# Behind attention: the first feed-forward layer on three token tiles and then on the last, a projection moved into attention, results taken by ScalarE, the last group staggered

## Chip, cores and metric

The kernel runs on the eight cores of one Trainium2 chip. Each core computes 2048 of the 16384 tokens with the same program, and no core waits for another. The metric is the time of the whole execution on the device in microseconds (us), that of the slowest core. TensorE multiplies matrices into PSUM (eight banks of 512 float32 columns in each of 128 partitions), VectorE, ScalarE and GpSimd work on PSUM or SBUF, and SyncE issues most transfers.

## The reference

One post-norm transformer layer, with full (not masked) attention. The reshape of `(B, L, 1024)` to `(B * 16, 64, L)` makes each block of 64 consecutive tokens a head of its own, with 1024 keys and queries of 64 numbers.

```python
def attn(x, Wq, bq, Wk, bk, Wv, bv, Wo, bo):          # x: (2, 8192, 1024)
    Q = (x @ Wq + bq) / sqrt(1024); K = x @ Wk + bk; V = x @ Wv + bv
    Qr = transpose(Q.reshape(B * 16, 64, L), (0, 2, 1))
    w = softmax(matmul(Qr, K.reshape(B * 16, 64, L)), axis=-1)
    a = matmul(w, transpose(V.reshape(B * 16, 64, L), (0, 2, 1))).reshape(B, L, 1024)
    return a @ Wo + bo

def ffn(x, W1, b1, W2, b2):                           # quantize: to -1, 0, 1 by the mean of |W|
    h = relu(einsum('bsd,fd->bsf', x, quantize(W1)) + b1)
    return einsum('bsf,df->bsd', h, quantize(W2)) + b2

x = layernorm(x + attn(x, ...))
x = layernorm(x + ffn(x, ...))
```

`layernorm` subtracts the mean and divides by the standard deviation of the 1024 numbers of a token, with no weights.

## The kernel before

**Tiling.** A core's 2048 tokens are four blocks (`NB`) of 512, a block is four token tiles of 128 (t = 0 to 3) and eight head pairs (`NP`). Attention runs over 32 head pairs of 64 steps each, 2048 steps (`TOTAL`). In a step TensorE makes two score matmuls into `psS` (L737, L741), ScalarE takes their exponentials, 1024 columns in one operation (L796), and TensorE multiplies them with the values into `psO` (L760), some steps later. All else that TensorE does is cut into groups, listed in `GROUPS`: projections ("k", "q", "v"), the output projection of a token tile ("o"), 16 groups of the first feed-forward layer for a block ("f1": two of the 32 slices of the hidden numbers for 512 tokens), and 4 groups of the second layer ("f2": 512 output columns for two token tiles). Groups of `PRO` run ahead of attention, groups of `ATT` fill the slots that attention leaves free (L671, as pairs of 64-row matmuls), and groups of `TAIL` run behind it, whole (`whole_group`, L716).

**Order.** `plan()` deals out the slots of each step between value matmuls and fillers by a budget per step and by due times; `FILL_AT` says in which steps a group stands. VectorE, GpSimd and SyncE have programs written in the order of the steps: at the step in which a group ends (`ENDS`), VectorE takes its result out of PSUM (`evacuate`), GpSimd computes the inverse standard deviation (`inverse_std`, L387 and L390) and adds b2 (`add_b2`, L378), SyncE issues the transfers that follow. For an "o" group VectorE adds the projection to `x1`, takes moments (L865, L872), normalises to `x1bf` in bf16 (L886) and in place (L889); SyncE transposes the tile with a DMA into `x1T` (`transpose_x1`, L525), the input of the first layer. Behind attention all engines run through `TAIL` in its order.

**Of the last block**, "o" of the first two tiles (`EARLY = 2`) are fillers in attention. `TAIL` is "o" of tiles 2 and 3, the 16 "f1", the four "f2". Tile 3 needs the last head pair: behind the last value matmul VectorE copies `psO` to `o_sb` (`take_sums`, L940), inverts the sums in eight pieces (L948) and divides (L954) into `A`. Groups of `TAIL` use three pairs of PSUM banks in turn (`bank`); a group waits until the group three places before is taken out. The result of an "f1" group is two times 128 x 512 numbers, to which VectorE adds b1 and takes the maximum with 0 (L840) into `hT`. The first "f2" group waits for all of them.

**Weights** of the two layers pass through `ring`, six buffers of 512 KB, a chunk for each "f1" group and eight for each "f2" group; SyncE loads chunk c as soon as chunk c - 6 has been used (`load_chunk`, L492 and L495).

**The end.** After the last "f2" group VectorE adds its two halves to `x1` (L847), takes the moments of tiles 2 and 3, GpSimd inverts, VectorE normalises both tiles (L897) and SyncE stores 512 KB for each (L530).

Of the kernel before, what the change touches and what calls it, by code (L numbers as in the profile page):

```python
# [8 lines left out]
AF = mybir.ActivationFunctionType  # L9
ALU = mybir.AluOpType  # L10
# [25 lines left out]
EARLY = 2  # L36
# [20 lines left out]
TAIL = ffn_groups(NB - 1, EARLY)  # L57
# [98 lines left out]


# [32 lines left out]
def chunk_group(c):  # L190

    h, i = c // 48, c % 48
    if i < 16:
        return GIDX["f1", h, i], True
    return GIDX["f2", h, (i - 16) // 8], (i - 16) % 8 == 7


def chunk_inc(c):

    return sum(1 for k in range(c + 1) if not chunk_group(k)[1])  # L200


CHUNK_INC = [chunk_inc(c) for c in range(48 * NB)]


def chunk_use(c, last):

    at, i = FILL_AT[chunk_group(c)[0]], c % 48
    return at[15 * last] if i < 16 else at[(i - 16) % 8 * 8 + 7 * last]
# [18 lines left out]
def build_nc():  # L228
# [74 lines left out]
    with ExitStack() as es:  # L303
# [24 lines left out]
        pS, pV, pF, pW, pX = sem("pS"), sem("pV"), sem("pF"), sem("pW"), sem("pX")  # L328

        aExp = sem("aExp")  # L330
# [17 lines left out]
        def _(e):  # L348
# [73 lines left out]
            for t in range(EARLY, 4):  # L422
                inverse_std(t, 1)
                add_b2(NB - 1, t)
            inverse_std(0, 2)
            inverse_std(2, 2)

        @blk.sync
        def _(e):
# [50 lines left out]
            def load_chunk(c):  # L480

                if c >= WR:
                    G, ends = chunk_group(c - WR)
# [6 lines left out]
                i = c % 48  # L490
# [3 lines left out]
                else:  # L494
                    e.dma_start(ring[c % WR][:, :], AP(wq2h, (i % 16) * 262144, [[2048, 128], [1, 2048]])  # L495
# [47 lines left out]
            for s in range(TOTAL):  # L543
# [26 lines left out]
                while chunk < 48 * NB:  # L570
                    if chunk >= WR:
                        G, ends = chunk_group(chunk - WR)
                        if G >= NATT:
                            break
# [9 lines left out]
            for t in range(EARLY, 4):  # L584
                transpose_x1(NB - 1, t)
            while chunk < 48 * NB:
                load_chunk(chunk)
                chunk += 1
            for t in range(4):
                store_y(NB - 1, t)  # L590
            for t in range(4):
                e.wait_ge(sY[t], 16 * NB)

        @blk.tensor
        def _(e):
            def group_wait(G, second):

                prev = bank(G)[1]
                if prev >= 0:
                    e.wait_ge(vEv, 2 * prev + 1 + second)  # L600
# [16 lines left out]
            def ffn1_operands(G, tile, kc, lo, hi):  # L617

                _, h, i = GROUPS[G]
                at = tile * 1024 + kc * 128  # L620
                return ring[(48 * h + i) % WR][lo:hi, at:at + 128], x1T[lo:hi, kc * 512:kc * 512 + 512]

            def ffn2_operands(G, tile, oc, lo, hi):

                _, h, i = GROUPS[G]
                c = 48 * h + 16 + 8 * i + oc // 4
# [4 lines left out]
                        "f1": ffn1_operands, "f2": ffn2_operands}  # L631
# [398 lines left out]
```

## Time and profile before

| What | Value |
|---|---|
| time, median of three runs | 2133.85 us (2133.65 to 2140.35) |
| the profiled execution | 2130.05 us |
| its span on the slowest core (core 6) | 2128.4 us |
| spans of the eight cores | 2119.4 to 2128.4 us |
| mean granted TensorE clock of the cores | 0.989 to 0.992 of full speed |
| ScalarE busy | 1887.0 us (89%) |
| VectorE busy | 813.3 us (38%) |

The profile is of one execution. A page of it sums up busy times; the trace behind it answers for any stretch what ran, what an engine waited for, and which chain of work ended last. Times in the rows count from the span's start. A busy time of TensorE is not TensorE at its peak: a matmul of 512 columns is listed with 376 to 380 ns, though the next starts after 216.

### The profile page before, as it was taken

The numbers are of one execution on the slowest core, as the hardware profiler recorded it, in microseconds if no ns is written. First come the engines' busy times: TensorE is split into PE (matmuls) and PEld (weight loads), VectorE is DVE, ScalarE is ACT, GpSimd is POOL, SyncE is SP. The second block draws the span as 40 slices with busy tenths as digits, with TensorE's granted clock in tenths as the row PEclk, the third lists the DMA queues.
The fourth block names the chain that finished last, engine by engine and source line by source line (L and its number), as shares of the span: only waits on it lengthen the run. The fifth ranks groups of instructions, "written<-read, shape, count | busy, mean of one in ns | idle before, by whom it ended". The sixth has DMA issues, their size and how long they took to land.

```text
span 2128.4 us, 42566 instructions; the slowest of 8 cores (2119.4 to 2128.4 us)
## 1 busy us (share of the span) xinstructions
PE 2035.8 (96%) x17744; PEld 965.7 (45%) x17744; DVE 813.3 (38%) x1018; ACT 1887.0 (89%) x2050; POOL 114.9 (5%) x116
## 2 busy tenths in 40 slices
PE   3999999999999999999999999999999999999698
PEld 1454444444445555444455454444355454444243
DVE  1354445555684455432432212224322321224432
ACT  0699989999999999999999999999999999999100
POOL 0000110000020000010200000102100000102100
PEclk9999999999999999999999999999999999999899
DMA  9865784555865557443311112423211112322157
GB/s 165 173 144 114 133 193 122 133 117 140 206 149 158 144 159 207 138 153 106 78 41 56 41 55 95 135 95 103 43 51 46 56 58 87 135 95 80 41 172 252
DMA packets 118414, 248.26 MB, mean 117 GB/s; under 512 B 51536, under 2 KB 51792, under 8 KB 117328
## 3 DMA queue, kind: packets, MB, share of 16 engines
q1 hardware_dynamic: 113760, 224.59, 38.9%
q0 software_dynamic: 4464, 20.97, 5.0%
q8 instruction: 140, 2.29, 0.4%
q14 instruction: 50, 0.41, 0.1%
HBM read 218.26 MB, written 35.65 MB: 119 GB/s over the span
## 4 chain that ended last, share of the span: by engine, by line
PE 77%; ACT 9%; DMA 5%; issue 4%; DVE 3%; POOL 1%; another core or an unknown queue 0%; SPq 0%; DVEq 0%; POOLq 0%
PE psO L760 33%; PE psF L671 21%; ACT PT L796 9%; PE psS L741 8%; PE psS L737 8%; PE psS L716 4%; PE psF L716 3%; DMA Wk_sb<-Wk 1%; DVE rec L948 1%; DMA grow<-gscr 1%; DMA gscr<-gacc 1%; DMA wq<-qout 1%; DMA Wch<-W 1%; DMA x<-x 1%; DVE x L837 0%
## 5 line engine op out<-in xcount | busy, mean ns | idle before, releaser
L796 ACT ACTIVATE PT<-psS 128x1024 bf16<-128x1024 f32 x2048 | 1885.5, 1060 | 90.3 <-PE psS L741 86.6
L760 PE MATMUL psO<-PT,V 64*128 64x512 bf16 x8192 | 1294.7, 377 | 3.3 <-DVE o_sb L941 2.3
L737 PE MATMUL psS<-Q,K 64*128 64x512 bf16 x2048 | 772.2, 377 | 17.4 <-ACT PT L796 14.1
L741 PE MATMUL psS<-Q,K 64*128 64x512 bf16 x2048 | 771.9, 377 | 0.0
L760 PEld LDWEIGHTS psO<-PT,V 64*128 64x128 bf16 x8192 | 436.7, 94 | 455.8 <-PE psO L760 95.5
L737 PEld LDWEIGHTS psS<-Q,K 64*128 64x128 bf16 x2048 | 191.0, 93 | 227.7 <-ACT PT L796 145.7
L671 PE MATMUL psF<-x1T,ring 64*128 64x512 bf16 x1536 | 269.9, 376 | 0.1
L671 PE MATMUL psF<-ring,hT 64*128 64x512 bf16 x1536 | 260.2, 376 | 2.3 <-DMA ring<-wq 1.8
L948 DVE RECIPROCAL rec<-o_sb 64x128 f32<-64x128 f32 x256 | 215.8, 903 | 4.6
L741 PEld LDWEIGHTS psS<-Q,K 64*128 64x128 bf16 x2048 | 191.1, 93 | 53.5 <-issue 1.3
L840 DVE TENSOR_SCALAR hT<-psF,b1c 128x512 bf16<-128x512 f32 x106 | 74.7, 746 | 331.6 <-PE psF L671 321.3
L940 DVE COPY o_sb<-psO 128x512 f32<-128x512 f32 x32 | 22.1, 691 | 347.7 <-PE psO L760 347.7
L671 PEld LDWEIGHTS psF<-x1T,ring 64*128 64x128 bf16 x1536 | 98.8, 94 | 76.8 <-issue 8.1
L671 PEld LDWEIGHTS psF<-ring,hT 64*128 64x128 bf16 x1536 | 79.8, 94 | 94.6 <-PE psF L671 9.9
L387 POOL TENSOR_SCALAR vareps<-mv 128x1 f32<-128x1 f32 (+1 forms) x24 | 5.4, 225 | 1623.3 <-DVE mv L872 1623.3
L925 DVE SCALAR_TENSOR_TENSOR qout<-Wch,thr,tq 128x1024 bf16<-128x1024 f32 x64 | 87.9, 1374 | 7.0 <-DVE tq L924 0.5
L847 DVE TENSOR_TENSOR x<-psF,x 128x512 f32<-128x512 f32 x28 | 18.0, 686 | 174.3 <-PE psF L671 148.5
L913 DVE TENSOR_REDUCE gcol<-Wch 128x1 f32<-128x1024 f32 x64 | 75.3, 1212 | 20.5 <-DMA Wch<-W 20.3
L671 PE MATMUL psF<-Wo_sb,A 64*128 64x512 bf16 x448 | 80.2, 381 | 3.0 <-DVE x L837 2.7
L671 PE MATMUL psF<-Wq_sb,xT 64*128 64x512 bf16 x480 | 81.5, 376 | 0.2 <-DVE stg L832 0.2
L671 PE MATMUL psF<-xT,Wv_sb 64*128 64x512 bf16 x384 | 73.3, 384 | 3.8 <-DVE stg L829 3.7
L954 DVE TENSOR_TENSOR A<-o_sb,rec 64x512 bf16<-64x512 f32 x64 | 67.2, 1050 | 4.3
(68 smaller groups left out, 768.2 us busy)
## 6 DMA issues: line engine op xcount, KB each, us to landing
ring<-wq SPq DMA_DIRECT2D x192, 512.0 KB, 3.8
Wch<-W SPq DMA_DIRECT2D x128, 512.0 KB, 6.8
wq<-qout SPq DMA_DIRECT2D x64, 256.0 KB, 6.8
Q<-qs SPq DMA_DIRECT2D x64, 128.0 KB, 4.3
x<-x POOLq DMA_DIRECT2D x16, 512.0 KB, 7.0
y<-x SPq DMA_DIRECT2D x16, 512.0 KB, 3.7
xT<-xT POOLq DMA_DIRECT2D x4, 1024.0 KB, 35.4
qs<-stg SPq DMA_DIRECT2D x32, 128.0 KB, 3.9
```

The costliest lines, as they stand in the source:

```text
L671: return e.matmul(out, st, mv_, start=first, stop=(k == n - 1), tile_position=(lo, 0))
L716: mm = e.matmul(out, st, mv_, start=(kc == 0), stop=(kc == n - 1))
L737: mm = e.matmul(psS[:, at:at + 512], K[0:64, g * 128:g * 128 + 128], Q[0:64, q:q + 512], start=True, stop=True, tile_position=(0, 0))
L741: e.matmul(psS[:, at + 512:at + 1024], K[64:128, g * 128:g * 128 + 128], Q[64:128, q:q + 512], start=True, stop=True, tile_position=(64, 0 ...
L760: return e.matmul(psO[:, half * 512:half * 512 + 512], V[lo:lo + 64, v:v + 128], PT[lo:lo + 64, at:at + 512], start=(g == 0 and first and ...
L796: e.activation(PT[:, (s % PTR) * 1024:(s % PTR) * 1024 + 1024], psS[:, (s % 2) * 1024:(s % 2) * 1024 + 1024], AF.Exp, scale=SOFT_SCALE)._w ...
L840: ins = e.tensor_scalar(hT[:, oc * 512:oc * 512 + 512], ps, b1c[:, oc:oc + 1], 0.0, ALU.add, ALU.max)
L913: e.reduce_sum(gcol[:, i:i + 1], Wch[:, c:c + 1024], AX.X, apply_absolute_value=True).then_inc(vPrep, 1)
L925: e.scalar_tensor_tensor(qout[:, q:q + 1024], Wch[:, c:c + 1024], thr[:, 2 * w:2 * w + 1], tq[:, :], ALU.is_gt, ALU.subtract).then_inc(vPr ...
L940: e.tensor_copy(o_sb[:, 0:512], psO[:, 0:512])
L948: e.reciprocal(rec[:, c:c + 1024 // RECS], o_sb[64:128, c:c + 1024 // RECS]).then_inc(vRec, 1)
L954: e.tensor_tensor(AP(A2, par * 64 * 4096 + (p % NP) * 64, [[4096, 64], [512, 8], [1, 64]]), AP(o_sb, par, [[1024, 64], [2, 8], [16, 64]]), ...
```

## The change

`EARLY` is 3: "o" of tile 2 is a filler in attention too. The first layer of the last block is split by tokens for its first eight chunks: "e1" groups multiply a chunk with tiles 0 to 2 (384 columns), "g1" groups multiply the same chunk, loaded again, with tile 3 (128 columns); the other eight chunks run on all four tiles as "f1". `TAIL` is now four "e1", "o" of tile 3, four "e1", eight "f1", eight "g1", four "f2". ScalarE takes the results of "e1", "f1" and "g1" (one activation with b1 as bias and Relu), counted by `aEv`; `TAKEN` counts a group's place for the engine that takes it. For the last head pair `take_sums` goes and inversion and division read `psO`. The last "f2" group runs in `last_group`: tile 2 two chunks ahead of tile 3, with an event `pT` of its own; VectorE takes each tile as it comes, and normalises and SyncE stores the halves of a tile apart.

```diff
-EARLY = 2
+EARLY = 3
...
-TAIL = ffn_groups(NB - 1, EARLY)
+E1 = 8
+TAIL = ([("e1", NB - 1, i) for i in range(E1 // 2)] + [("o", NB - 1, 3)]
+        + [("e1", NB - 1, i) for i in range(E1 // 2, E1)] + [("f1", NB - 1, i) for i in range(E1, 16)]
+        + [("g1", NB - 1, i) for i in range(E1)] + [("f2", NB - 1, i) for i in range(4)])
+HIDDEN = {"e1": (0, 384), "f1": (0, 512), "g1": (384, 512)}
...
+BY_ACT = {G for G in range(NATT, len(GROUPS)) if GROUPS[G][0] in HIDDEN}
+TAKEN = {G: 2 * sum(1 for k in range(G) if (k in BY_ACT) == (G in BY_ACT)) for G in range(len(GROUPS))}
...
+CHUNKS = [c for G, (kind, h, i) in enumerate(GROUPS)
+          for c in ([(G, i, True)] if kind in HIDDEN else
+                    [(G, 16 + (i % 2) * 8 + k, k == 7) for k in range(8)] if kind == "f2" else [])]
...
-            for t in range(EARLY, 4):
-                inverse_std(t, 1)
-                add_b2(NB - 1, t)
+            inverse_std(3, 1)
+            add_b2(NB - 1, 3)
             inverse_std(0, 2)
-            inverse_std(2, 2)
+            inverse_std(2, 1)
+            inverse_std(3, 1)
...
-            for t in range(EARLY, 4):
-                transpose_x1(NB - 1, t)
-            while chunk < 48 * NB:
+            while chunk < len(CHUNKS):
+                if CHUNKS[chunk][0] == GIDX["f1", NB - 1, E1 + 3]:
+                    transpose_x1(NB - 1, 3)
                 load_chunk(chunk)
                 chunk += 1
+            store_y(NB - 1, 0)
+            store_y(NB - 1, 1)
+            for t in (2, 3):
+                for half in range(2):
+                    e.wait_ge(vY, 4 * NB - 1 + (t - 2) * 2 + half)
+                    e.dma_start(AP(yh, ((NB - 1) * 512 + t * 128) * 1024 + half * 512, [[1024, 128], [1, 512]]),
+                                x1[:, t * 1024 + half * 512:t * 1024 + half * 512 + 512]).then_inc(sY[t], 16)
...
+            def last_group(G):
+
+                order = [(0, 0), (0, 1)] + [x for k in range(6) for x in ((0, k + 2), (1, k))] + [(1, 6), (1, 7)]
...
+            for G in range(NATT, len(GROUPS)):
+                if G in BY_ACT:
+                    kind, _, i = GROUPS[G]
+                    first, end = HIDDEN[kind]
+                    e.wait_ge(pF, G + 1)
+                    for tile, ps in enumerate(out_banks(G)):
+                        oc = 2 * i + tile
+                        e.activation(hT[:, oc * 512 + first:oc * 512 + end], ps[:, 0:end - first], AF.Relu,
+                                     bias=b1c[:, oc:oc + 1]).then_inc(aEv, 1)
...
+                last = p == NB * NP - 1
                 if k == 0:
-                    e.wait_ge(vO, p + 1)
+                    e.wait_ge(pV if last else vO, 64 * (p + 1) if last else p + 1)
...
+                sums = psO if last else o_sb
+                e.reciprocal(rec[:, c:c + 1024 // RECS], sums[64:128, c:c + 1024 // RECS]).then_inc(vRec, 1)
...
+            G = len(GROUPS) - 1
+            for t, ps, ready, count in ((2, out_banks(G)[0], pT, 1), (3, out_banks(G)[1], pF, G + 1)):
+                at = t * 1024 + 512
+                e.wait_ge(ready, count)
+                e.tensor_tensor(x1[:, at:at + 512], ps, x1[:, at:at + 512], ALU.add).then_inc(vEv, 1)
+                half_moments(G, t, 1)
+                moments((t,))
```

TensorE's queue directly behind the last value matmul, before: `Wo_sb` and `A` are the output projection ("o" of tiles 2 and 3), `x1T` and `ring` the first layer.

```order
L716 MATMUL psF<-Wo_sb,A_49 128x512 [waits vMul,vEv]
L716 MATMUL psF<-Wo_sb,A_49 128x512 [waits vEv]
L716 MATMUL psF<-Wo_sb,A_49 128x512 x14
L716 MATMUL psS<-Wo_sb,A_49 128x512 [waits vMul]
L716 MATMUL psS<-Wo_sb,A_49 128x512 x15
L716 MATMUL psS<-x1T,ring_79 128x512 [waits sX1T0,sX1T1,sRing0]
L716 MATMUL psS<-x1T,ring_79 128x512 x15
```

The same place after the change.

```order
L730 MATMUL psF<-x1T,ring_79 128x384 [waits sX1T0,sX1T1,sRing0,vEv]
L730 MATMUL psF<-x1T,ring_79 128x384 [waits vEv]
L730 MATMUL psF<-x1T,ring_79 128x384 x14
L730 MATMUL psS<-x1T,ring_80 128x384 [waits sRing1]
L730 MATMUL psS<-x1T,ring_80 128x384 x15
L730 MATMUL psS<-x1T,ring_81 128x384 [waits sRing2]
L730 MATMUL psS<-x1T,ring_81 128x384 x15
L730 MATMUL psF<-x1T,ring_82 128x384 [waits sRing3,aEv]
L730 MATMUL psF<-x1T,ring_82 128x384 [waits aEv]
L730 MATMUL psF<-x1T,ring_82 128x384 x14
L730 MATMUL psS<-Wo_sb,A_49 128x512 [waits vMul,aEv]
```

Four groups of the first layer on 384 columns now stand in front of tile 3's projection, which alone waits for the division (`vMul`); tile 2's projection stands in attention.

VectorE's last rows before: `x_50` is `x1`, `mv` the moments.

```order
L847 TENSOR_TENSOR x_50<-psF,x_50 128x512 [waits pF]
L847 TENSOR_TENSOR x_50<-psF,x_50 128x512
L865 BN_STATS stats<-x_50 128x6 [waits vEv] x2
L872 BN_AGGR mv<-stats 128x2 [waits vSt]
L872 BN_AGGR mv<-stats 128x2
L897 TENSOR_SCALAR x_50<-x_50,mv,rstd 128x1024 [waits vMv,gRstd]
L897 TENSOR_SCALAR x_50<-x_50,mv,rstd 128x1024 [waits gRstd]
```

And after.

```order
L1043 TENSOR_TENSOR x_50<-psS,x_50 128x512 [waits pT]
L907 BN_STATS stats<-x_50 128x6 [waits vEv]
L914 BN_AGGR mv<-stats 128x2 [waits vSt]
L1043 TENSOR_TENSOR x_50<-psS,x_50 128x512 [waits vMv,pF]
L907 BN_STATS stats<-x_50 128x6 [waits vEv]
L914 BN_AGGR mv<-stats 128x2 [waits vSt]
L1050 TENSOR_SCALAR x_50<-x_50,mv,rstd 128x512 [waits vMv,gRstd]
L1050 TENSOR_SCALAR x_50<-x_50,mv,rstd 128x512
L1050 TENSOR_SCALAR x_50<-x_50,mv,rstd 128x512 [waits gRstd]
L1050 TENSOR_SCALAR x_50<-x_50,mv,rstd 128x512
```

Tile 2's sum and moments moved in front of the wait for the last matmul (`pF`), to an event of their own (`pT`), and the normalisations work on halves.

## Rows read from the trace of the kernel before

**Rows 1.** The page: its first line, and the exponentials' group (busy, mean ns).

```profile
span 2128.4 us, 42566 instructions; the slowest of 8 cores (2119.4 to 2128.4 us)
...
L796 ACT ACTIVATE PT<-psS 128x1024 bf16<-128x1024 f32 x2048 | 1885.5, 1060 | 90.3 <-PE psS L741 86.6
```

**Rows 2.** The chain that ended last, behind attention: start us, us, what.

```profile
1979.39 1.06 PE psO L760 x8
...
1980.61 0.69 DVE o_sb L940
...
1982.01 6.64 DVE rec L948 x8
...
1989.77 1.00 DVE A L954
...
2001.59 2.74 DMA x1T<-x1bf
...
2004.58 5.06 PE psS L716 x16
2009.63 3.45 PE psF L716 x16
...
2061.54 1.42 DVE hT L840 x2
...
2063.32 13.97 PE psF L716 x64
```

**Rows 3.** Who waited for whom from 1980 on: us in total, times, longest.

```profile
PE psS L716 <- DMA x1T<-x1bf: 8.6, 1, 8.6
PE psS L716 <- DVE A L954: 6.9, 1, 6.9
...
PE psF L716 <- DVE hT L840: 1.9, 1, 1.9
```

**Rows 4.** Windows: us, busy (x) of PE, PEld, DVE, ACT, POOL, PEclk, DMA share, GB/s.

```profile
1990.00:1995.00 5.00, 4.08 (x13) 1.59 (x14) 3.53 (x7) 0.00 (x0) 0.79 (x2) 0.61 0.00 0
1995.00:2005.00 10.00, 1.41 (x7) 0.43 (x6) 5.79 (x9) 0.00 (x0) 5.47 (x4) 0.79 0.23 52
2005.00:2010.00 5.00, 5.00 (x19) 2.03 (x18) 0.26 (x1) 0.00 (x0) 0.00 (x0) 0.75 0.01 3
...
2070.00:2080.00 10.00, 10.00 (x48) 4.58 (x47) 2.48 (x4) 0.00 (x0) 0.00 (x0) 1.00 0.97 313
```

**Rows 5.** Timeline, 2118 to the end: VectorE and SyncE's queue.

```profile
2118.84 1.29 DVE L847 TENSOR_TENSOR x<-psF,x 128x512 f32<-128x512 f32 x2 [11.26 <-PE psF L716]
...
2121.42 0.28 DVE L872 BATCH_NORM_AGGREGATE mv<-stats 128x2 f32<-128x12 f32 x2
...
2123.12 1.53 DVE L897 TENSOR_SCALAR x<-x,mv,rstd 128x1024 f32<-128x1024 f32 x2 [1.42 <-POOL rstd L390]
2124.01 1.05 SPq L530 DMA_DIRECT2D y<-x  x2
```

**Rows 6.** Windows in attention's last stretch, with fillers and without.

```profile
1897.00:1930.90 33.90, 33.78 (x312) 14.60 (x310) 4.26 (x7) 33.90 (x38) 0.00 (x0) 1.00 0.24 78
...
1957.40:1970.10 12.70, 11.78 (x104) 4.39 (x100) 1.97 (x4) 12.70 (x16) 3.15 (x3) 1.00 0.10 22
1970.10:1977.40 7.30, 6.05 (x50) 2.00 (x48) 0.00 (x0) 7.30 (x10) 0.00 (x0) 1.00 0.00 0
```

**Rows 7.** Timeline, 1954 to 1965, VectorE and SyncE: token tile 1 behind its projection.

```profile
1955.05 1.29 DVE L837 TENSOR_TENSOR x<-psF,x 128x512 f32<-128x512 f32 x2 [4.09 <-PE psF L671]
...
1959.19 0.81 DVE L886 TENSOR_SCALAR x1bf<-x,mv,rstd 128x1024 bf16<-128x1024 f32 x1 [1.35 <-POOL rstd L390]
...
1960.08 1.23 SPq L525 DMA_TRANSPOSE x1T<-x1bf  x1
```

**Rows 8.** The tile ring, 2030 on: duration ns min/median/max of weight loads, and landings.

```profile
L716 PEld LDWEIGHTS psS<-x1T,ring x96: 97/98/98, 2033.4 to 2060.8; 128*128 128x128 bf16 x96
...
DMA to landing us min/median/max: 3.7/5.0/6.9
```

More of the change, by code:

```diff
@@ L187 @@
 QUANT_AT = {i - 64: s for s, i in PREP.items() if i >= 64}
[L190 to L203, printed above, removed]
+CHUNKS = [c for G, (kind, h, i) in enumerate(GROUPS)
+          for c in ([(G, i, True)] if kind in HIDDEN else
+                    [(G, 16 + (i % 2) * 8 + k, k == 7) for k in range(8)] if kind == "f2" else [])]
+CHUNK = {}
+for number, (G, _, _) in enumerate(CHUNKS):
+    CHUNK.setdefault(G, number)
+CHUNK_INC = [sum(1 for _, _, last in CHUNKS[:c + 1] if not last) for c in range(len(CHUNKS))]
 def chunk_use(c, last):
-    at, i = FILL_AT[chunk_group(c)[0]], c % 48
-    return at[15 * last] if i < 16 else at[(i - 16) % 8 * 8 + 7 * last]
+    at, i = FILL_AT[CHUNKS[c][0]], CHUNKS[c][1]
+    return at[15 * last] if i < 16 else at[i % 8 * 8 + 7 * last]
 assert all(QUANT_AT[2 * c + 1] + 10 < chunk_use(c, 0) for c in range(32))
@@ L482, in load_chunk @@
                 if c >= WR:
-                    G, ends = chunk_group(c - WR)
+                    G, _, ends = CHUNKS[c - WR]
                     if ends:
@@ L569, in _ @@
                         load_kv(h, ((s + STEPS) % HSTEPS - KV_AT) // 16)
[L570 removed]
+                while chunk < len(CHUNKS):
                     if chunk >= WR:
[L572 to L573 removed]
+                        if CHUNKS[chunk - WR][0] >= NATT:
                             break
@@ L583, in _ @@
                     chunk += 1
-            for t in range(EARLY, 4):
-                transpose_x1(NB - 1, t)
-            while chunk < 48 * NB:
+            while chunk < len(CHUNKS):
+                if CHUNKS[chunk][0] == GIDX["f1", NB - 1, E1 + 3]:
+                    transpose_x1(NB - 1, 3)
                 load_chunk(chunk)
                 chunk += 1
+            store_y(NB - 1, 0)
[5 more added lines that the diff above has]
+                                x1[:, t * 1024 + half * 512:t * 1024 + half * 512 + 512]).then_inc(sY[t], 16)
             for t in range(4):
-                store_y(NB - 1, t)
-            for t in range(4):
-                e.wait_ge(sY[t], 16 * NB)
+                e.wait_ge(sY[t], 16 * NB + (16 if t >= 2 else 0))
         @blk.tensor
@@ L599, in group_wait @@
                 if prev >= 0:
-                    e.wait_ge(vEv, 2 * prev + 1 + second)
+                    e.wait_ge(aEv if prev in BY_ACT else vEv, TAKEN[prev] + 1 + second)
             def proj_operands(G, tile, kc, lo, hi):
@@ L715, in whole_group @@
                         st, mv_ = OPERANDS[kind](G, tile, kc, 0, 128)
-                        mm = e.matmul(out, st, mv_, start=(kc == 0), stop=(kc == n - 1))
+                        first, end = HIDDEN.get(kind, (0, 512))
+                        mm = e.matmul(out[:, 0:end - first], st, mv_, start=(kc == 0), stop=(kc == n - 1))
                     if kc == n - 1:
@@ L719, in whole_group @@
                     elif kind == "f2" and kc % 4 == 3:
+                        mm.then_inc(pW, 1)
+            def last_group(G):
+                order = [(0, 0), (0, 1)] + [x for k in range(6) for x in ((0, k + 2), (1, k))] + [(1, 6), (1, 7)]
+                X, Y = out_banks(G)
+                group_inputs(G)
+                for tile, c in order:
+                    for oc in range(4 * c, 4 * c + 4):
+                        if tile == 0 and oc % 4 == 0:
+                            chunk_input(G, oc)
+                        if oc == 0:
+                            group_wait(G, tile)
+                        st, mv_ = ffn2_operands(G, tile, oc, 0, 128)
+                        mm = e.matmul(Y if tile else X, st, mv_, start=(oc == 0), stop=(oc == 31))
+                    if c == 7:
+                        mm.then_inc(pF if tile else pT, 1)
+                    elif tile == 1:
                         mm.then_inc(pW, 1)
@@ L785, in _ @@
                 pass
-            for G in range(NATT, len(GROUPS)):
+            for G in range(NATT, len(GROUPS) - 1):
                 whole_group(G)
+            last_group(len(GROUPS) - 1)
         @blk.scalar
@@ L859, in half_moments @@
             def half_moments(G, t, half):
-                e.wait_ge(vEv, 2 * G + 1 + (half if GROUPS[G][0] == "o" else t % 2))
+                e.wait_ge(vEv, TAKEN[G] + 1 + (half if GROUPS[G][0] == "o" else t % 2))
                 if half == 0 and moved[0] > 0:
```

48 lines of the change are left out of this document (28 added, 20 removed).

## Prediction

> **What bounds the kernel now.** I read the mean clock and spans first, then the chain of waits from the end backwards, then the list of waits and the windows of the last 150 us, because the change touches only the end of the program. All times are of core 6, the slowest. Its span is 2128.4 us; the profiled execution took 2130.05 us, so 1.65 us lie outside the span [rows 1]. That execution is 3.8 us under the median of the runs shown (2133.85); I work out a difference within the span and take it from the median.
>
> Up to the end of attention ScalarE's exponentials set the pace: 2048 of them, 1885.5 us busy [rows 1]. The last value matmul ends at 1980.45 (1979.39 + 1.06). From there to the end, 147.95 us, the chain is one thread [rows 2]. VectorE copies the sums (from 1980.61), inverts them (1982.01, 6.64 us) and divides (until 1990.77); only then can TensorE project token tile 3. Tile 2's projection also stands here, though its inputs are older. Tile 3 is normalised and transposed (2001.59 + 2.74), and at 2004.58 the first layer starts for all four tiles at once. It is TensorE alone until 2061.5; then one evacuation (1.42 us) stands between the layers, and the second layer runs from 2063.32 to 2118.74. The reader is to see three holes in TensorE's row: 6.9, 8.6 and 1.9 us [rows 3]. The long holes cost twice: the granted clock is 0.61, 0.79 and 0.75 in the stretches around them against 1.00 later [rows 4], that is, TensorE fell to 1.2 GHz while idle, so the first group after the second hole took 5.06 us where the next took 3.45 [rows 2]; I count the same 1.6 us for the projection behind the first. Behind the last matmul there remain 9.7 us of sums, moments, normalisation and store [rows 5].
>
> **The change part by part.** Let A be the end of the last value matmul.
>
> *Tile 2 projected inside attention.* 16 slots of two matmuls go into steps 2025 to 2035 of 2048. Is there room? Between 1957.4 and 1977.4 TensorE issues 104 + 50 = 154 matmuls in 20.0 us; with 32 more it is 186, or 9.3 per us. In the filled stretch before, it issues 312 in 33.9 us, 9.2 per us, and ScalarE is busy for all 33.90 us [rows 6]. So the filling hides under the exponentials: I take A + 0.2 us. The bounds: 0, and 16 x 0.216 = 3.45 us if none of it hides. The first slot waits until tile 1 has left the same bank; that evacuation ends at 1956.34 [rows 7], about when step 2025 comes. Tile 1 needed from 1955.05 to 1960.08 from evacuation to transpose, and the transpose takes 2.74 us [rows 2, 7]: 7.8 us. Tile 2 follows 13 steps (12 us) later, so it is in place near 1974.8, some 5.6 us before A.
>
> *First layer on three tiles while VectorE inverts.* The matmuls e1 stream 384 columns where 512 take 3.45 / 16 = 0.216 us, so 0.162 each by proportion; a weight load takes 98 ns [rows 8] and fits under it. Eight groups of 16: 20.7 us. Four of them (10.4 us) lie in front of tile 3's projection. On VectorE the two copies from 1980.61 to 1982.01 go (the last pair is read from PSUM directly), so inversion and division end about 1.4 us earlier, near A + 8.9, and the projection is reached at A + 10.6: the 6.9 us hole is covered with 1.7 us to spare. If the division from PSUM took twice its 2.0 us, 0.4 us would show. Tile 3's projection costs 3.45 us at full clock instead of 5.06. From its end to the first layer lies the second hole, 8.6 us [rows 3], with the same operations in it; four more e1 groups cover it with 10.4 us. So that hole goes too, with 1.8 us of slack. In SyncE's queue the transpose now waits behind the loads of earlier chunks and in front of that for f1 group 11; that chunk is wanted some 15 us later, against a landing of 5.0 us, 6.9 at most [rows 8].
>
> *The remaining groups.* f1 on four tiles: 8 x 3.45 = 27.6 us. Then g1, the last tile for the first eight chunks: 128 matmuls of 128 columns. No row shows one so narrow. From below, columns alone give 0.054 us each (6.9 us); from above, a recorded weight load and the columns one after the other give 0.098 + 0.054 = 0.152 (19.5 us). The next load starts while a matmul streams, so I take the middle between 0.054 and 0.098, 0.076: 9.7 us. The Trainium skill ("TensorE: Matmul & The Clock Gate", section "Back-to-back issue gap") states a sustained 81 ns for 128 columns, by which g1 would be an estimated 10.4 us and the time 0.7 us more. The same passage states 131 ns for 512 columns, where [rows 2] have 216; there the measurement decides, and no row here tests the 81.
>
> g1 loads eight chunks a second time (4 MB more). When it starts, five are in the ring; the other three and those of the second layer follow, one for each that is freed. In the second layer a chunk is used every 13.8 / 8 = 1.73 us with the DMA engines 0.97 busy at 313 GB/s [rows 4], and no wait for it shows [rows 3]. At one chunk per 1.73 us, g1's last lands about 7.2 us after g1 begins (a lone landing of 3.7 [rows 8], and two more) and is wanted at 8.5; the second layer's first at 8.9, wanted at 10.8. I cost this at nothing, and at 2 us if a landing is as late as 6.9.
>
> *ScalarE takes the results.* An exponential over 1024 columns takes 1060 ns [rows 1]; a pair of results of 512 columns or fewer is below that twice over, while TensorE gives 2.6 us (e1), 3.45 us (f1) and about 1.2 us (g1) for a pair. Three banks alternate, so ScalarE is on the path once: after the last g1 group the second layer waits for its pair. Two operations of 128 columns: between 0.8 and 1.9 us (VectorE's pair of 512, [rows 3]); I take 1.1. VectorE loses 32 evacuations that no one waited for except at that place.
>
> *Second layer and end.* 256 matmuls as before: 2118.74 - 2063.32 = 55.4 us. The last group runs token tile 2 two chunks (8 matmuls, 1.73 us) ahead of tile 3. Before, VectorE did both tiles' sums and moments after the last matmul: 2118.84 to 2121.70, then GpSimd to 2123.12, two normalisations of 0.77 us, and behind the second, near 2124.7, the last store, 3.7 us from the end of the span [rows 5]. Now tile 2's sum and moments are nearly done when tile 3 ends; half of 2.6 us remains (1.3), then 1.4 for GpSimd, two half normalisations (0.8) and a store of half the size, for which I take 2.9 us (between 2.2 and 3.7). With 0.6 us for handovers that no second tile covers: 7.0 us instead of 9.7.
>
> **How the numbers follow.** After: 0.2 + 20.7 + 3.45 + 27.6 + 9.7 + 1.1 + 55.4 + 7.0 = 125.15 us behind A. Before: 147.95. The difference is 22.8 us; 2133.85 - 22.8 = **2111.0**. Of it, 15.5 us are the two long holes, 3.2 the slow clock, 3.45 tile 2's projection, 2.7 the end and 0.8 the evacuation between the layers, less 0.2 in attention and less 2.8 because 128 columns cost more than a quarter of 512 (sum 22.65; rounding is the rest).
>
> **The rivals.**
> (a) *Weight loads bind g1*: 128 x 0.152 = 19.5 us, 9.8 more: 2120.8. For it: each of these matmuls has its own load of 98 ns. Against: the loads run beside the stream of the matmul before.
> (b) *A cover is too short*: attention grows by up to 3.45 us, the ring is late by 2, or tile 3 by 1 to 2: 2113 to 2118. For it: the spare times are only 1.7 and 1.8 us.
> (c) *The narrow matmuls keep TensorE at 1.2 GHz* through e1 and g1: 20.7 + 9.7 = 30.4 us more, 2141.4, slower by 7.6. It decides the sign once 45.6 us of work run at the low level. Against: in the trace the clock fell in this stretch only where TensorE sat idle for 6.9 and 8.6 us [rows 3, 4], and after the change no hole over 2 us is left; in attention, with 64-row matmuls, it is 1.00 [rows 6]. The Trainium skill speaks for (c) (same page, section "Why this matters for your kernels"): matmuls thinner than 512 should be made contiguous or padded, else the clock goes back and forth. By that rule the time is (c)'s.
> (d) *The change doesn't do what it says*: tile 2 or its transpose misses A, e1 waits for it, and the hole only moves. If all of 15.5 + 3.2 us came back, 2129.7, within 0.3%. Against: 5.6 us of slack.
>
> Chances: forecast, with g1 between its lower bound and 0.098 and the covers holding (2107 to 2115), 0.64; (a) 0.13; (b) 0.14; (c) 0.03; (d) and other mishaps that leave it within 0.3% 0.04; below 2107, 0.02. A change of 0.3%, 6.4 us, is about what a measurement of this kernel tells from none. So faster 0.93, same 0.04, slower 0.03. The range reaches from all small terms at their lower ends (g1 6.9, the pair 0.8, the store 2.2: 2111 - 3.8 = 2107, and 1 us for scatter) to (b) and most of (a): 2106 to 2119.
>
> **What would show it.** TensorE's row without a hole over 2 us between A and the last matmul, and a granted clock of 1.00 there; e1 groups of 2.6 us; g1's group time decides (a): 1.2 us, or 2.4. The wait of tile 3's projection for the division absent; the first e1 matmul right behind the last value matmul; exponentials without idle time after 1957; the second layer at 13.8 us a group without waits for the ring; the end 7 us. Wrong would be: a clock of 0.5 in e1 or g1, waits for ring chunks in the second layer, or an attention that ends over 1 us later.

## The result, and the profile after

The changed kernel takes 2113.68 us (median of four runs, 2112.18 to 2113.83) where the kernel before, timed beside it, takes 2136.23 (four runs, 2133.65 to 2140.35): 22.55 us less, a ratio of 0.989 with a 95% interval of 0.988 to 0.991. The prediction said 2111.0 with a range of 2106 to 2119, and faster.

The profiled execution took 2113.83 us; its span and the group of the exponentials answer to [rows 1].

```profile
span 2112.2 us, 42923 instructions; the slowest of 8 cores (2098.2 to 2112.2 us)
...
L829 ACT ACTIVATE PT<-psS 128x1024 bf16<-128x1024 f32 x2048 | 1885.6, 1058 | 96.0 <-PE psS L773 89.7
```

The moment A at which attention ends differs from core to core and from execution to execution by more than some effects below are worth: 1970.5 to 1980.4 us before, 1972.1 to 1986.2 after, and that scatter is there already at the 500th of 2048 steps. All comparisons from here on therefore use **R, the time from the end of the last value matmul (A) to the end of a core's span**, as a mean over the eight cores of a profiled execution. Before, R is 148.75 us (148.0 to 150.0 over the cores); after, 126.19 (125.6 to 126.7). The difference, 22.56 us, agrees with that of the medians. (In some of the profiles some cores lost time ahead of A, which R does not contain; in that of the second experiment cores 4 and 5 ran nearly all of the stretch at a granted clock of 0.81 and are left out.)

The chain that ended last, on core 4, from the last value matmul on (start us, us, what). It answers to [rows 2].

```profile
1985.15 1.04 PE psO L792 x8
1986.19 2.71 PE psF L730 x16
1988.90 5.20 PE psS L730 x32
1994.10 2.60 PE psF L730 x16
...
1996.75 6.00 PE psS L730 x31
...
2010.60 3.40 PE psF L730 x15
...
2038.25 5.23 DMA ring<-wq
...
2043.73 1.12 PE psS L730 x16
...
2044.95 1.12 PE psS L730 x16
...
2046.22 1.14 PE psF L730 x16
...
2047.44 0.37 ACT hT L839
...
2048.65 5.12 PE psS L730 x23
...
2095.57 5.77 DMA ring<-wq
...
2101.47 2.32 PE psS L748 x10
...
2103.84 1.26 PE psS L748 x5
```

The reader is to see that the chain is now TensorE's row: the first e1 group starts at 1986.19, the instant at which the value matmuls end (1985.15 + 1.04), and neither VectorE's inversion nor the DMA transpose stands in it. Two links were not there before, and both are transfers of weights into the ring, at 2038.25 and at 2095.57. The list of waits says the same (engine, line, waited for: us, times, longest; from 1980 on, TensorE's rows of PSUM groups behind attention). It answers to [rows 3].

```profile
PE psS L730 <- ACT hT L839: 1.3, 1, 1.3
...
PE psS L730 <- DMA ring<-wq: 1.1, 1, 1.1
...
PE psS L748 <- DMA ring<-wq: 0.8, 1, 0.8
```

The holes of 8.6 and 6.9 us are gone; what is left is 1.3 us for the last pair of results between the layers and 1.9 us for ring chunks. The windows (us, busy (x) of PE, PEld, DVE, ACT, POOL, PEclk, DMA share, GB/s) answer to [rows 4].

```profile
1989.00:1997.00 8.00, 7.95 (x50) 4.73 (x49) 6.03 (x7) 3.35 (x7) 0.00 (x0) 1.00 0.54 178
1997.00:2011.00 14.00, 13.95 (x81) 7.89 (x81) 4.32 (x7) 4.35 (x9) 3.14 (x3) 1.00 0.59 155
...
2038.00:2048.00 10.00, 8.01 (x129) 7.30 (x127) 0.00 (x0) 6.08 (x18) 0.00 (x0) 1.00 0.88 290
2048.00:2105.00 57.00, 55.17 (x250) 24.89 (x256) 10.86 (x19) 0.07 (x1) 1.17 (x4) 1.00 0.87 294
```

The granted clock is 1.00 (2.4 GHz) in each, and so it is on all eight cores from A to the last matmul; TensorE is busy in all but 0.1 us from 1989 to 2011. Only the windows of g1 (2038 to 2048) and of the second layer show idle time.

Of the timeline (start us, us, engine line op, out<-in, count), the transposes of tiles 2 and 3 on SyncE, the division, and the second to fourth of the g1 groups on TensorE with results that ScalarE takes:

```profile
1977.77 1.23 SPq L534 DMA_TRANSPOSE x1T<-x1bf  x1
...
1993.11 2.05 DVE L1000 TENSOR_TENSOR A<-psO,rec 64x512 bf16<-64x512 f32 x2
...
2005.34 1.24 SPq L534 DMA_TRANSPOSE x1T<-x1bf  x1
...
2038.91 1.06 PE L730 MATMUL psF<-x1T,ring 128*128 128x128 bf16 x16
...
2039.80 1.95 PE L730 MATMUL psS<-x1T,ring 128*128 128x128 bf16 x32
2040.06 0.62 ACT L839 ACTIVATE hT<-psF,b1c 128x128 bf16<-128x128 f32 x2
```

Tile 2's transpose is issued at 1977.77; with the 2.74 us of [rows 2] it is in place 5.7 us before A (the prediction: 5.6). The division ends at 1995.16, 1.6 us before tile 3's projection starts (predicted slack: 1.7; on six of the other cores it is 1.4). Sixteen g1 matmuls take 0.89 us from start to start (2038.91 to 2039.80), 0.056 us each.

The end, which answers to [rows 5]:

```profile
2105.19 0.69 DVE L1043 TENSOR_TENSOR x<-psS,x 128x512 f32<-128x512 f32 x1 [0.79 <-PE psS L748]
...
2106.78 0.21 DVE L914 BATCH_NORM_AGGREGATE mv<-stats 128x2 f32<-128x12 f32 x1
2107.17 2.15 DVE L1050 TENSOR_SCALAR x<-x,mv,rstd 128x512 f32<-128x512 f32 x4 [0.18 <-DVE mv L914]
...
2107.79 1.97 SPq L602 DMA_DIRECT2D y<-x  x4
```

One sum of 512 columns stands behind the last matmul (2105.10) where two stood, and from there to the end it is 7.1 us instead of 9.6 (means of the eight cores, 7.15 and 9.59).

### The profile page after: what moved, and what is told of

Read it like the earlier page. It is cut to its first block, busy times and chain, and to the rows that moved or that the text cites. A ratio compares the mean times of both kernels' runs of the same rounds, so it can differ in the third digit from the quotient of the medians.

```text
span 2112.2 us, 42923 instructions; the slowest of 8 cores (2098.2 to 2112.2 us)
## 1 busy us (share of the span) xinstructions
PE 2034.1 (96%) x17876; PEld 976.0 (46%) x17888; DVE 790.3 (37%) x986; ACT 1910.5 (90%) x2098; POOL 115.6 (5%) x118
## 4 chain that ended last, share of the span: by engine, by line
PE 76%; ACT 10%; DMA 6%; issue 4%; DVE 3%; another core or an unknown queue 0%; POOL 0%; SPq 0%; DVEq 0%; POOLq 0%; ACTq 0%
PE psO L792 33%; PE psF L684 21%; ACT PT L829 10%; PE psS L773 8%; PE psS L769 8%; PE psS L730 4%; DMA Wv_sb<-Wv 2%; PE psF L730 2%; DMA gscr<-gacc 1%; DVE rec L994 1%; DMA grow<-gscr 1%; DMA ring<-wq 1%; DMA wq<-qout 1%; DMA Wch<-W 1%; PE psS L748 0%
## 5 line engine op out<-in xcount | busy, mean ns | idle before, releaser
L994 DVE RECIPROCAL rec<-o_sb 64x128 f32<-64x128 f32 x248 | 209.2, 904 | 4.5
L882 DVE TENSOR_SCALAR hT<-psF,b1c 128x512 bf16<-128x512 f32 x96 | 67.7, 746 | 321.5 <-PE psF L684 321.5
```

Source lines behind the costliest of these rows:

```text
L882: ins = e.tensor_scalar(hT[:, oc * 512:oc * 512 + 512], ps, b1c[:, oc:oc + 1], 0.0, ALU.add, ALU.max)
L994: e.reciprocal(rec[:, c:c + 1024 // RECS], sums[64:128, c:c + 1024 // RECS]).then_inc(vRec, 1)
```

## The experiments

The theory is that of the prediction: the gain is made of separate parts, two long holes with the slow clock behind them (15.5 + 3.2 us), tile 2's projection (3.45), the end (2.7) and the evacuation (0.8). The rivals are that a part is worth something else because another part needs it, and that what is left (ring, last pair of results) has other causes than the ones read above. Runs 1 to 5 undo one part each; 6 to 8 change one size or one place; the last four are the change again and a kernel made from what the others showed. R with the change is 126.2; its two repeats gave 126.8 and 126.45, so a difference of half a microsecond in R says nothing. The edits are shown without the places that only follow from them: where the order of groups changes, tile 3's transpose is put at another chunk in SyncE's program.

### 1. The first layer unsplit

```diff
-TAIL = ([("e1", NB - 1, i) for i in range(E1 // 2)] + [("o", NB - 1, 3)]
-        + [("e1", NB - 1, i) for i in range(E1 // 2, E1)] + [("f1", NB - 1, i) for i in range(E1, 16)]
-        + [("g1", NB - 1, i) for i in range(E1)] + [("f2", NB - 1, i) for i in range(4)])
+TAIL = ([("o", NB - 1, 3)] + [("f1", NB - 1, i) for i in range(16)]
+        + [("f2", NB - 1, i) for i in range(4)])
...
```

> Measure R: us from the end of the last value matmul to the end of the span; mean of eight cores 148.7 before, 126.2 after the change. Here the first layer runs unsplit again behind tile 3's projection (16 groups on 512 columns); all else is the change. My theory (both long holes and the slow clock behind them come back): projection at 9.0, 5.1 at the low clock, hole of 8.6, first layer 56.9, R = 144.3, that is +18.1. Rival (the gain lies in ScalarE, tile 2 and the end, the split only moves work): R up by 3 or less.

Measured: R 145.8 us (144.5 to 146.9). TensorE's long waits behind attention, core 0:

```profile
PE psF L728 <- DVE A L998: 9.2, 1, 9.2
PE psS L728 <- DMA x1T<-x1bf: 8.2, 1, 8.2
```

And two windows of the same core, inside the holes and the groups behind them:

```profile
1985.00:1994.00 9.00, 4.00 (x10) 1.57 (x11) 4.61 (x6) 0.00 (x0) 0.00 (x0) 0.50 0.00 0
1999.00:2008.00 9.00, 3.68 (x9) 1.34 (x10) 1.74 (x3) 0.00 (x0) 3.13 (x3) 0.50 0.13 29
```

Both holes are back, the first longer than in [rows 3] since tile 2's projection no longer stands in front of it, and both are followed by work at 1.2 GHz (PEclk 0.50). The split is worth 19.6 us: with it alone undone, all other parts together leave only 3.0 of the 22.6. The theory of this run said 18.1; the prediction's terms, 15.5 + 3.2 less the 2.8 for narrow matmuls, come to 15.9. They have the cause right and are too small: the first hole is 2.3 us longer than in [rows 3], and matmuls of 128 columns lose nothing (see below).

### 2. Tile 2's projection behind attention again

```diff
-EARLY = 3
+EARLY = 2
...
-TAIL = ([("e1", NB - 1, i) for i in range(E1 // 2)] + [("o", NB - 1, 3)]
-        + [("e1", NB - 1, i) for i in range(E1 // 2, E1)] + [("f1", NB - 1, i) for i in range(E1, 16)]
+TAIL = ([("o", NB - 1, 2), ("o", NB - 1, 3)] + [("e1", NB - 1, i) for i in range(E1)]
+        + [("f1", NB - 1, i) for i in range(E1, 16)]
...
```

> Token tile 2 is projected behind attention again, directly in front of tile 3; then the eight groups on three tiles and the rest of the change. R is 126.2 with the change. The prediction's sum counted tile 2's projection as 3.45 us of its own: by that R = 129.6. Rival theory (the parts are not additive: without tile 2 the groups on three tiles can't start, VectorE first ends the division at 9.0, then normalises tile 2, whose transpose lands at 17): R = 141, +14.8.

Measured: R 139.0 to 139.8 on five cores, 141.6 on core 0. Two rows of the waits of core 1:

```profile
PE psS L731 <- DVE A L1001: 5.5, 1, 5.5
PE psS L731 <- DMA x1T<-x1bf: 1.9, 1, 1.9
```

The part that the prediction entered with 3.45 us is worth 13. Without tile 2 in attention only its projection (3.45 us) can stand under VectorE's inversion: e1 needs three tiles, so the first hole returns at 5.5 us with a stretch of low clock (1.2 GHz) behind it, and part of the second (1.8 to 2.9 us). The parts are not additive; the sum of the prediction is right only because all of them are there.

### 3. VectorE takes the results

```diff
-BY_ACT = {G for G in range(NATT, len(GROUPS)) if GROUPS[G][0] in HIDDEN}
+BY_ACT = set()
...
-                    elif kind == "f1":
+                    elif kind in HIDDEN:
+                        first, end = HIDDEN[kind]
...
-                        ins = e.tensor_scalar(hT[:, oc * 512:oc * 512 + 512], ps, b1c[:, oc:oc + 1], 0.0,
-                                              ALU.add, ALU.max)
+                        ins = e.tensor_scalar(hT[:, oc * 512 + first:oc * 512 + end], ps[:, 0:end - first],
+                                              b1c[:, oc:oc + 1], 0.0, ALU.add, ALU.max)
```

> VectorE takes the results of the first layer again, in program order, so the first three-tile group's result waits behind the inversion and division. R is 126.2 with the change. The prediction's term (ScalarE matters only at the step between the layers): R = 126.8, +0.6. Rival (the fourth three-tile group needs the first one's bank, which VectorE frees at 10.3 instead of 4: TensorE stands for 2.4 us): R = 129.2, +3.0.

Measured: R 131.4 (129.0 to 134.9). The chain of core 0 from A on:

```profile
1987.52 2.71 PE psF L730 x16
1990.23 5.21 PE psS L730 x32
...
1995.49 0.04 DVE A L1001
...
1996.52 1.15 DVE hT L883 x2
...
1997.81 4.28 PE psF L730 x15
```

VectorE's results of e1 now queue behind its division (A, 1995.49), so the fourth e1 group waits 1.9 us for a bank, and the group then takes 4.28 us for 15 matmuls that take 2.4 at full clock. The window behind that wait, and one behind the ring waits of g1:

```profile
1998.50:2001.50 3.00, 3.00 (x11) 1.46 (x10) 1.26 (x3) 0.00 (x0) 0.00 (x0) 0.50 0.00 0
...
2053.00:2059.50 6.50, 4.87 (x24) 2.76 (x25) 0.61 (x2) 0.00 (x0) 0.00 (x0) 0.51 0.98 314
```

On core 0 the wait of 1.9 us so costs about two more at 1.2 GHz; the same wait stands on all eight cores, and the clock fell behind it on six of them, not on cores 2 and 5. ScalarE's part is worth 3 us (core 5, where the clock stays at 1.00 to the last matmul, has 129.0) to 5, not the 0.8 of the prediction: not because its operations are shorter (a pair of 512 columns takes 1.27 us against 1.42 in [rows 2]), but because it is free while VectorE inverts. The cores without the second low stretch (3, 4, 5 and 7) have 129.0 to 130.8.

### 4. No stagger in the last group

```diff
-            for G in range(NATT, len(GROUPS) - 1):
+            for G in range(NATT, len(GROUPS)):
...
-            last_group(len(GROUPS) - 1)
...
-            for t, ps, ready, count in ((2, out_banks(G)[0], pT, 1), (3, out_banks(G)[1], pF, G + 1)):
+            for t, ps, ready, count in ((2, out_banks(G)[0], pF, G + 1), (3, out_banks(G)[1], pF, G + 1)):
```

> The last group of the second layer runs its two tiles in step again; halves and separate moments stay. R is 126.2 with the change. Theory: tile 2's sum and moments (1.75 us) come behind the last matmul, and the wait for a ring chunk inside the last group (0.7 to 1.5 us by core after the change) goes: R = 127.0, +0.85. Rival (the ring wait has nothing to do with the stagger): +1.75 and the wait stays.

Measured: R 127.4 (126.2 to 128.4). Two rows of the chain of core 0 behind the last matmul:

```profile
2096.62 0.70 DVE x L1042
...
2098.59 0.70 DVE x L1042
```

The two tiles' sums, 1.97 us apart, now both follow the last matmul, and the end is 9.06 on every core instead of 7.09 on most. In exchange no core waits for the ring in the last group, where with the change each waits 0.7 to 1.5 us. So the stagger saves 1.97 us at the end and pays about 0.8 of it back. Net 1.2 by the means, and 0.9 on the six cores whose clock stays at 1.00 here (127.1; on cores 0 and 2 it fell among the g1 groups, R 128.3 and 128.4). By the order of the matmuls (four of 0.216 us for a tile and chunk) the lead costs the last chunk slack on both sides: it is wanted 10.4 us into the group instead of 12.1, and its buffer comes free after 5.2 instead of 3.5.

### 5. The last pair's sums copied out first

```diff
-                sums = psO if last else o_sb
+                sums = o_sb
...
+            take_sums(p)
...
```

> The last pair's sums are copied out of PSUM first again (1.4 us on VectorE); all else is the change. R is 126.2 with the change, where the division ended 1.6 us before TensorE came to tile 3. Theory (covered): R = 126.2 to 126.4. Rival (on the path): +1.4.

Measured: R 127.35 (125.9 to 128.9). A row of the waits of core 2, at tile 3's projection:

```profile
PE psS L730 <- issue: 0.4, 1, 0.4
```

The division now ends 10.4 us behind A instead of 9.0, just 0.1 before the fourth e1 group does. The projection starts 10.65 to 10.90 us behind A instead of 10.34 to 10.56: 0.31 to 0.35 later on each of the eight cores, though the profile names no engine for this gap. So the cover is used up, and reading the sums from PSUM is worth 0.3 us of the 1.4 that the copies take. Of the rest of the 1.2 us, 0.8 lies in the end (7.84 to 8.35 us instead of 7.09), where VectorE's rows are the same and the last store lands later. Why an edit 115 us earlier should do that was not found; in the total this run is inconclusive.

### 6. Six split chunks instead of eight

```diff
-E1 = 8
-TAIL = ([("e1", NB - 1, i) for i in range(E1 // 2)] + [("o", NB - 1, 3)]
-        + [("e1", NB - 1, i) for i in range(E1 // 2, E1)] + [("f1", NB - 1, i) for i in range(E1, 16)]
+E1 = 6
+TAIL = ([("e1", NB - 1, i) for i in range(4)] + [("o", NB - 1, 3)]
+        + [("e1", NB - 1, i) for i in range(4, E1)] + [("f1", NB - 1, i) for i in range(E1, 16)]
...
```

> Six chunks instead of eight are split by tiles: four groups in front of tile 3's projection, two behind it, ten groups on all tiles, six on the last. R is 126.2 with the change. Theory (tile 3's chain of 8.6 us is covered by 5.2 us only): a hole of 3.4 us, R = 129.3, and up to 1.6 us more if the clock falls in it. Rival (the cover is generous): less than +1.

Measured: R 129.2 (127.4 to 131.4). Core 1:

```profile
PE psS L730 <- DMA x1T<-x1bf: 3.1, 1, 3.1
```

With 5.2 us of cover instead of 10.4, a wait of 3.1 to 3.4 us for tile 3's transpose appears, so that hole needs 8.3 to 8.6 us, as in [rows 3]. Eight chunks leave 1.8 to 2.1 us, as predicted. Behind this wait the clock fell to 1.2 GHz on five cores and stayed at 1.00 on three (0, 2 and 3), with waits of 3.1 us on the five and of 3.1 to 3.4 on the three.

### 7. Narrow groups dealt out between the wide ones

```diff
-        + [("e1", NB - 1, i) for i in range(E1 // 2, E1)] + [("f1", NB - 1, i) for i in range(E1, 16)]
-        + [("g1", NB - 1, i) for i in range(E1)] + [("f2", NB - 1, i) for i in range(4)])
+        + [("e1", NB - 1, i) for i in range(E1 // 2, E1)]
+        + [g for i in range(E1) for g in (("f1", NB - 1, E1 + i), ("g1", NB - 1, i))]
+        + [("f2", NB - 1, i) for i in range(4)])
...
```

> The groups of the last tile stand one by one between the groups on four tiles instead of in a row behind them, so that chunks are used every 2.2 us and not every 0.9. R is 126.2 with the change. Theory (the eight narrow groups used chunks faster than the ring brings them): no ring wait in them, 7.15 us instead of 9.1 for the eight, R = 124.2, landings near 5 us when the second layer starts instead of 7 to 9. Rival (narrow matmuls cost 0.070 us by themselves): R stays within 0.5 of 126.2.

Measured: R 124.0 (123.4 to 124.8). No wait for the ring is left in the first layer on any core; a g1 group takes 0.89 us in its place between two f1 groups, as on core 0:

```profile
2028.75 0.89 PE psF L731 x16
```

The last nine chunks asked for before the second layer starts land after 4.2 to 5.6 us on this core, after 5.2 to 8.8 on core 4 of the change. This shows what held g1 in the change: not TensorE, whose narrow groups are as fast as their columns, but chunks that are used every 0.89 us and land slower than that.

### 8. The lead of tile 2 put late in the last group

```diff
-                order = [(0, 0), (0, 1)] + [x for k in range(6) for x in ((0, k + 2), (1, k))] + [(1, 6), (1, 7)]
+                order = ([x for k in range(4) for x in ((0, k), (1, k))] + [(0, 4), (0, 5), (1, 4), (0, 6), (1, 5), (0, 7),
+                         (1, 6), (1, 7)])
```

> In the last group the two tiles run in step for four chunks, and only then does tile 2 get two chunks ahead; the end is the same. R is 126.2 with the change. Theory (the early lead asks for the last chunk 5.2 us after its buffer came free, against a landing of 5.8): no ring wait in the last group, R = 125.3. Rival (the transfer itself is late there, whatever the order): the wait stays, R = 126.2.

Measured: R 125.5 (124.5 to 127.6). The wait for the ring in the last group is gone on all eight cores, the end is 7.33 us on most instead of 7.09: a gain of 0.7, hardly more than the repeats scatter; the vanished wait is the finding. It tells where the wait of run 4 came from.

### 9 to 12. The change again, and the three repairs together

The kernel `all_three` deals out the narrow groups, puts the lead late, and lets the first group of the second layer (tiles 0 and 1) wait only for the last wide results instead of for all.

```diff
...
+        + [g for i in range(6) for g in (("f1", NB - 1, E1 + i), ("g1", NB - 1, i))]
+        + [("f1", NB - 1, 14), ("f1", NB - 1, 15), ("g1", NB - 1, 6), ("g1", NB - 1, 7)]
...
-                if kind == "f2" and i == 0:
-                    e.wait_ge(aEv if G - 1 in BY_ACT else vEv, TAKEN[G - 1] + 2)
+                if kind == "f2" and h < NB - 1 and i == 0:
+                    e.wait_ge(vEv, TAKEN[G - 1] + 2)
+                if kind == "f2" and h == NB - 1 and i in (0, 2):
+                    e.wait_ge(aEv, TAKEN[GIDX["f1" if i == 0 else "g1", h, 15 if i == 0 else E1 - 1]] + 2)
...
```

> The change itself once more, beside the kernel before and the version below on the same chip. R (us from the last value matmul to the end, mean of eight cores) 126.2, time 0.9891 of before within 0.002.

> Last tile's groups between those on four tiles (the last two behind them), the late lead in the last group, and the second layer's first group waits only for the results that it reads (token tiles 0 and 1), the third for those of the last tile. By the single runs, 126.2 - 2.0 - 0.8 and 1.2 more for the wait between the layers: R = 122.2, and the time lower than the change's by 0.19%, near 0.9872 of before. Rival (the wait between the layers only moves into the first group as a ring wait): R = 123.3.

> The change again, timed on another occasion, since the last runs scattered. R 126 to 127, with one or two cores near 130 where the clock falls to 1.2 GHz behind the waits for ring chunks in the last tile's groups; time 0.989 of before, within 0.002.

> The version with all three edits again: R = 121.8 to 122.2 on every core, no granted clock below 1.00 between attention and the last matmul, time 0.987 of before, within 0.002, and below the change's.

Measured R: the change 126.8 (125.3 to 130.1) and 126.45 (125.0 to 128.5); `all_three` 121.92 (121.8 to 122.3) and 121.85 (121.8 to 122.0). All 16 cores of the latter lie under all 24 cores of the change's three profiles, by 4.6 us in the mean. Core 0 of `all_three` from A on, in three windows:

```profile
1984.00:2040.00 56.00, 56.00 (x363) 31.33 (x362) 12.49 (x17) 20.39 (x42) 3.14 (x3) 1.00 0.61 203
2040.00:2062.00 22.00, 22.00 (x127) 10.94 (x125) 2.48 (x4) 2.41 (x6) 0.00 (x0) 1.00 0.88 283
2062.00:2097.00 35.00, 35.00 (x163) 15.88 (x162) 7.47 (x14) 0.00 (x0) 0.94 (x2) 1.00 0.85 288
```

TensorE is busy for every one of 113 us, at 1.00, and the last matmul ends 114.5 us behind A on all 16 cores. In whole times the two kernels can't be told apart with confidence: the ratios to the kernel before are 0.989 [0.983, 0.995] and 0.986 [0.979, 0.993] for the change, 0.987 [0.976, 0.997] and 0.984 [0.978, 0.990] for `all_three`; the intervals overlap. What is shown is the stretch behind A. The first two repairs gave 2.2 and 0.7 us alone; the third was not run by itself. The three together give 4.3 against the same first profile of the change, and the wait between the layers did not come back as a wait for the ring.

The repeats of the change also showed what it costs when the clock falls among the g1 groups. Core 0 of the first repeat, chain:

```profile
2032.29 7.88 DMA ring<-wq
...
2040.41 1.55 PE psF L730 x16
...
2043.03 7.03 PE psS L730 x21
```

And a window behind that wait:

```profile
2041.00:2047.00 6.00, 4.92 (x20) 2.21 (x18) 0.00 (x0) 0.62 (x2) 0.00 (x0) 0.50 0.96 307
```

The chunk landed 7.88 us after its issue where core 4 of the first profile shows 5.23, TensorE waited 2.4 us, and the work behind ran at 1.2 GHz: 21 matmuls of 512 columns in 7.03 us instead of 4.5. R is 130.1 there, and 129.2 on core 4, where the clock fell too, though its waits there are of 0.7 to 1.5 us only; 125.3 to 126.7 on the others. In the second repeat it fell on core 3 (R 128.5) behind a wait of 1.76 us, and not on core 5 behind one of 1.77. On the cores whose clock stayed at 1.00 the change's three profiles agree: 126.2, 125.9 and 126.2.

## Why the prediction held, step by step

Core 4 of the first profile of the change against the sum of the prediction, in us:

| Step | predicted | measured |
|---|---|---|
| attention, tile 2's projection in it | 0.2 | 0 |
| e1, eight groups | 20.7 | 20.95 |
| tile 3's projection | 3.45 | 3.4 |
| f1, eight groups | 27.6 | 27.65 |
| g1, eight groups | 9.7 | 9.15 |
| last pair of results | 1.1 | 1.3 |
| second layer | 55.4 | 56.45 |
| end | 7.0 | 7.1 |
| sum behind A | 125.15 | 126.0 |

**What held as worked out.** From step 2025 to the last exponential it is 20.0 us on all eight cores before and after, so the 32 additional matmuls hide. The covers held with nearly the slack forecast (1.4 to 1.6 us for the division; tile 3's transpose landed 1.6 to 2.5 us before its first reader), so rival (b) did not come. Rival (d) did not either: the first e1 matmul starts with the end of the value matmuls. The columns set the price of e1 (2.60 us a group), and the end is 0.1 off.

**The total is closer than its parts.** 22.8 us were forecast and 22.6 measured, but the sum behind A is 126.2 in the mean of the cores and not 125.15. It comes out because the 147.95 before was read on core 6, which has the smallest R of the eight (mean 148.75). That agreement is luck; the range did not need it. Of the 2.7 us between 2111.0 and the measured 2113.68, 2.4 are the kernel before, which took 2136.23 beside the change and not 2133.85.

**g1: right sum, wrong parts.** The step "I take the middle, 0.076" failed: a 128-column matmul with its own weight load starts every 0.056 us, the lower bound, and 128 of them are 7.2 us. The remaining 2 us are the ring, which the prediction "cost at nothing": it let chunks be wanted every 1.2 us, which only the mis-sized matmul made true. With 0.89 us per group the sixth chunk was late by 1.1 (issued 2038.25, landed 5.23 later, where the prediction took a lone landing of 3.7), and the last three groups start 1.22 and 1.27 apart instead of 0.89. These two gaps are landings as well: the chunks of the last two groups, issued at 2039.14 and 2040.04, landed at 2044.70 and 2045.98, each 0.25 us before its group's first matmul, which is the handover of the sixth too; and run 7 shows that the gaps go when the groups stand apart. The two errors cancelled. Rival (a), loads binding at 0.152, is out: sixteen loads of a recorded 98 ns each start 0.056 apart, so they overlap one another. The 81 ns that the Trainium skill states ("TensorE: Matmul & The Clock Gate", section "Back-to-back issue gap") is not what this kernel shows either; the measurement decides.

**The second layer: an unforeseen 0.8 us.** The step that entered it "as before" missed that the stagger moves the demand for the last chunks: with tile 2 two chunks ahead the last chunk is wanted 1.7 us earlier and its buffer comes free 1.7 us later, which leaves 5.2 us, and the chunk issued at 2095.57 takes 5.77. Runs 4 and 8 show both sides of it. A wait for the ring in the second layer was one of the signs of being wrong that the prediction gave. So of the 2.5 us that the end gives (9.6 to 7.1), 0.8 come back.

**The clock.** Rival (c) had narrow matmuls keep TensorE at 1.2 GHz. In the profile of the change the granted clock is 1.00 through e1 and g1 on all eight cores, so matmuls of 384 and 128 columns do not by themselves lower it here. The Trainium skill's advice on thin matmuls (same page, section "Why this matters for your kernels"), by which the clock would go back and forth, is not borne out by that profile. A small form of the rival exists, though: among the g1 groups the clock fell on two cores of eight in one repeat and on one core in the other, and R is 128.5 to 130.1 there. Every fall stood behind waits, but no length of wait decides it (2.4 us on one of these cores, none over 1.5 on another). `g1_between_f1` and `all_three` show it on none of 24 cores between attention and the last matmul; they have the same narrow matmuls, but neither eight groups of them in a row nor waits for the ring among them. So whether the waits alone do it, or the waits together with the row of narrow groups, stays open.

**The decomposition was wrong.** The prediction split the gain into terms; undone one at a time the parts are worth 19.6 (split), 13 (tile 2 in attention), 3 to 5 (ScalarE), 1.2 (stagger) and 0.3 (sums from PSUM). They add to far more than 22.6, because three of them share the two holes: the split needs tile 2's operand and a free engine for its results. Without the split (run 1) the others are worth 3.0 us together. The term "3.45 tile 2's projection" and the term "0.8 evacuation" were not the worth of those parts, only what was left of them once the others were granted.

## What to carry to other kernels

Where a phase waits for one late operand, split it by that operand and start with what is there; ask of each part of such a change what returns when it alone is missing, since parts that need one another can each look like most of the gain (here 19.6 and 13 of 22.6 us). When the work per streamed chunk shrinks, compare the chunk's landing time with the new pace of use, and deal the short pieces out between long ones instead of in a row. Put the lead of a staggered finish as late as it still serves, and wait only for the operands that the next group reads.

## What the runs showed of the hardware

- Matmuls of 128 columns start 0.056 us apart, each with a weight load that is recorded with 98 ns (16 in 0.89 us); 384 columns take 0.163, 512 take 0.216. The recorded load time is no bound on the pace.
- When chunks are asked for every 0.9 us, as in g1 and where it gives way to the second layer (nine between 2038.25 and 2047.42), a chunk of 512 KB lands later than in [rows 8] (3.7/5.0/6.9). The tile ring, 2036 to 2049, core 4 of the change:

```profile
DMA to landing us min/median/max: 5.2/7.2/8.8
```

- No single length of wait on TensorE decided here whether the granted clock fell to 1.2 GHz. Behind attention it fell in or after every wait of 5.5 us or more (the kernel before, runs 1 and 2); behind 3.1 to 3.4 us on five cores of eight (run 6); behind 1.85 us on six of eight (run 3). Behind the waits of 0.3 to 1.5 us in and after g1 it did not fall in the first profile of the change, but it did on core 7 of run 8, where none is over 1.1 us.
- With the same rows on VectorE as in the change, the span ended 7.1 us behind the last matmul on most cores, up to 7.7 on one or a few cores of some other runs, and 7.8 to 8.4 on all cores of run 5; the last store lands later there, and the cause stays open.
